# Loading a streamed matrix from two issuing engines, even buffer slots from SyncE and odd ones from ScalarE

## The chip, the cores and the metric

One core of a Trainium2 chip runs the kernel. The metric is the device time of one execution in microseconds, the median of three runs. Single precision (4 bytes) throughout. The engines are TensorE (PE, and PEld for its weight loads), VectorE (DVE), ScalarE (ACT), GpSimd (POOL) and SyncE (SP). A name with a q behind it, as SPq, is the engine's own sequencer at such work as issuing a DMA.

## The reference

The input is a matrix adj of 8192 x 8192, features x of 8192 x 64 and random numbers u of 8192 x 64:

```python
keep = (u >= 0.1).astype(x.dtype)
x_drop = x * keep / (1.0 - 0.1)
h = x + jnp.matmul(adj, x_drop)
m = jnp.mean(h, axis=-1, keepdims=True)
v = jnp.var(h, axis=-1, keepdims=True)
out = (h - m) / jnp.sqrt(v + 1e-5)
```

The matrix has 268 MB and is read once; everything else is small (x and u have 2 MB each, and so has the output).

## The kernel before

**Tiling.** The host lays the matrix out, transposed, in pieces of 1 MB. The 8192 output rows are cut in 16 chunks of 512 (`COLS`), and each chunk's sum over 8192 nodes in 16 pieces. A piece is 128 partitions by 4 blocks (`PB`) by 512 columns, 8 KB in each partition. There are 16 slots in SBUF (`SLOTS`, the tensors `piece0` to `piece15`), and piece s of every chunk goes to slot s, so that a slot is used again one chunk later. The last chunk is cut in two narrow half chunks (`NARROW`) of 256 columns and 8 pieces each, from a tensor of its own, `adj_last`; its pieces have 8 blocks of 256 columns, again 1 MB. The last piece of all is loaded in two halves (`TAIL_PARTS`).

**TensorE** (`products`, line 139) multiplies each block by the 64 columns of dropped and centred features for it (`xdrop`), even blocks to the upper and odd blocks to the lower half of a PSUM accumulator, of which there are two, used by turns. It takes the pieces strictly in order, and waits for each by the semaphore of its slot, `piece_in[s]`. After a piece it raises `piece_used` by one. After the first piece of the next chunk it folds the finished chunk (`fold_rows`, line 154): small products with a stacked identity matrix that add the two halves and turn the result to rows on partitions.

**SyncE** issues all loads of the matrix (lines 99 to 119): 16 for the first chunk without a wait, then, in a hardware loop over chunks, one per slot, each behind a wait until the piece that was in the slot is used (line 109); the last chunk's at lines 111 to 119.

**ScalarE** issues the loads of x and u in quarters (line 205, 8 DMAs of 512 KB). Then for each chunk its `step` waits for the chunk's last piece to be used, copies the accumulator to SBUF (line 215; TensorE's fold waits for `sums_copied`), takes the square root of the variance (line 218), and issues the store of the finished rows (line 222).

**VectorE** first makes `xdrop` and the centred x from the quarters of x and u, and for each chunk adds x to the folded sums (line 277), squares, sums, takes the reciprocal of the root and scales (lines 281 to 292). It waits for a store of two chunks back before it writes `rows` again (`stored[i]`).

**DMA queues.** In the trace queue 1 carries what SyncE issues, and queue 10 what ScalarE issues.

Of the kernel before, what the change touches and what calls it, by code (L numbers as in the profile page):

```python
# [18 lines left out]
CHUNKS = N // COLS  # L19
J = COLS // P  # L20
SLOTS = 16
# [14 lines left out]
def graph_layernorm(nc, x, adj, adj_last, u, out):  # L36
# [6 lines left out]
    with ctx:  # L43
        def sb(name, shape):
            return ctx.enter_context(nc.sbuf_tensor(name, shape, fp32))
# [4 lines left out]
        def sem(name):  # L50
            return ctx.enter_context(nc.semaphore(name))

        pieces = [sb(f"piece{s}", [P, PB, COLS]) for s in range(SLOTS)]
# [16 lines left out]
        last_parts = [(sum(TAIL_PARTS[:n]), TAIL_PARTS[n]) for n in range(len(TAIL_PARTS))]  # L70

        narrow = [piece[:, :, :].rearrange("p b i -> p (b i)").rearrange("p (b i) -> p b i", i=LAST_COLS)
                  for piece in pieces]

        part_in = [sem(f"part_in{n}") for n in range(len(TAIL_PARTS))]
        piece_in = [sem(f"piece_in{s}") for s in range(SLOTS)]
        x_in = [sem(f"x_in{q}") for q in range(XQ)]
        piece_used = sem("piece_used")
# [17 lines left out]

        block = ctx.enter_context(nc.Block())

        @block.sync
        def _(sp):  # L100
            def load(c, s):
                sp.dma_start(pieces[s][:, :, :], adj[c * SLOTS + s, :, :, :]).then_inc(piece_in[s], 16)  # L102

            for s in range(SLOTS):
                load(0, s)
            with sp.Fori(1, CHUNKS - 1) as c:  # L106
                for s in range(SLOTS):

                    sp.wait_ge(piece_used, c * SLOTS + (s + 1 - SLOTS))  # L109
                    load(c, s)  # L110
            for s in range(SLOTS):

                sp.wait_ge(piece_used, (CHUNKS - 2) * SLOTS + s + 1)
                if s < SLOTS - 1:
                    sp.dma_start(narrow[s], adj_last[s, :, :, :]).then_inc(piece_in[s], 16)
                else:
                    for n, (b, size) in enumerate(last_parts):
                        sp.dma_start(narrow[s][:, b:b + size, :],
                                     adj_last[s, :, b:b + size, :]).then_inc(part_in[n], 16)

        @block.gpsimd
        def _(pool):
# [77 lines left out]
        @block.scalar  # L200
        def _(act):

            for q in range(XQ):
                for dst, src in ((x_sb, x), (u_sb, u)):
                    act.dma_start(dst[:, q * XB:q * XB + XB, :], src[:, q * XB:q * XB + XB, :]).then_inc(x_in[q], 16)

            act.wait_ge(eps_ready, 1)

            def step(c, i, used, block0, again=True, nj=J):

                act.wait_ge(piece_used, used)
                if again:

                    act.wait_ge(folded_ready, c - 1)
                nc.scalar.copy(sums_T[:, i, 0:nj * P], acc[i][:, 0:nj * P]).then_inc(sums_copied, 1)  # L215

                act.wait_ge(var_ready, c + 1)
                nc.scalar.activation(std[:, 0:nj], square_sum[:, 0:nj], ACT.Sqrt, bias=eps[:, :],  # L218
                                     scale=1.0 / D).then_inc(std_ready, 1)

                act.wait_ge(rows_ready, c + 1)
                act.dma_start(out[:, bass.ds(block0, nj), :], rows[:, i, 0:nj, :]).then_inc(stored[i], 16)

            def wide(c, i, again=True):
                step(c, i, c * SLOTS + SLOTS, c * J, again)

            wide(0, 0, again=False)
            wide(1, 1, again=False)
            with act.Fori(1, (CHUNKS - 2) // 2) as t:
                for i in range(2):  # L230
                    wide(t * 2 + i, i)
            wide(CHUNKS - 2, 0)
            for m in range(NARROW):
                c = CHUNKS - 1 + m
                used = (CHUNKS - 1) * SLOTS + (m + 1) * LAST_SLOTS
                if c == FINAL:
                    used += len(TAIL_PARTS) - 1
                step(c, c % 2, used, NB - J + m * LAST_J, nj=LAST_J)

            for i in range(2):  # L240
                act.wait_ge(stored[i], 16 * ((FINAL + 2 - i) // 2))
# [89 lines left out]
```

## Time and profile before

| | |
|---|---|
| runs, us | 664.34, 664.60, 664.64; median 664.6 |
| profiled execution: its span, us | 662.4 |
| median less that span, us | 2.2 |
| granted TensorE clock, mean | 0.999 |
| DMA | 274.88 MB, mean 415 GB/s over the span |
| TensorE, matmuls | busy 512.4 us, 77% |
| VectorE | busy 54.9 us, 8% |
| ScalarE | busy 17.1 us, 3% |

The span is that of the instructions of the profiled execution, and all times in the views count from its start; what the device does ahead and behind lies in the last difference. Busy time of an engine leaves out its DMA issues, branches and waits. A DMA share is the mean of the core's 16 DMA engines; it can come out a little over 1, since it sums the times of packets. The page gives a group of instructions by line, engine and operation, with the tile that it writes before the arrow and those that it reads behind it.

### The profile page before, as it was taken

Reading aid. Unit: us, or ns where it says so; the run is one execution under the profiler, and the core shown is the slowest. Engines: PE = TensorE matmul, PEld = TensorE weight load, DVE = VectorE, ACT = ScalarE, POOL = GpSimd, SP = SyncE. Lnnn points to the kernel's source line nnn. Section 1 sums busy time; section 2 is a strip of 40 time slices with the busy share of each in tenths; the row PEclk is TensorE's granted clock in tenths of the full one; section 3 lists DMA queues with packets and bytes.
Section 4 is the critical chain, followed back from the end, with each engine's and each line's share of the span. In section 5 each row is a group of like instructions: output and inputs, shape, how many; then the busy total and the mean of one; then the engine's idle time right before and its main releaser. Section 6 shows DMA issues by size and latency. Waiting matters only on the chain.

```text
span 662.4 us, 5938 instructions
## 1 busy us (share of the span) xinstructions
PE 512.4 (77%) x2304; PEld 150.5 (23%) x2304; DVE 54.9 (8%) x105; ACT 17.1 (3%) x36; POOL 0.9 (0%) x8
## 2 busy tenths in 40 slices
PE   0877778787877878778787887878778787788886
PEld 0222122121211212112122221222122221221443
DVE  2471001010000101001010010101001010010100
ACT  0002000000000000000000000000000000000000
POOL 0000000000000000000000000000000000000000
PEclk9999999999999999999999999999999999999999
DMA  8999999999999999999999999999999999999995
GB/s 344 419 422 420 423 421 422 422 421 422 422 423 423 421 423 422 422 423 423 421 422 424 421 423 422 423 422 422 423 421 423 423 421 423 423 421 422 419 423 225
DMA packets 40617, 274.88 MB, mean 415 GB/s; under 512 B 4512, under 2 KB 6688, under 8 KB 7968
## 3 DMA queue, kind: packets, MB, share of 16 engines
q1 hardware_dynamic: 37008, 268.45, 97.4%
q10 hardware_dynamic: 3600, 6.29, 2.5%
q8 instruction: 7, 0.11, 0.1%
q14 instruction: 2, 0.02, 0.0%
HBM read 272.63 MB, written 2.10 MB: 415 GB/s over the span
## 4 chain that ended last, share of the span: by engine, by line
DMA 65%; SPq 28%; PE 5%; issue 2%; DVE 0%; ACT 0%; DVEq 0%
DMA piece<-adj 57%; SPq L102 28%; DMA piece<-adj_last 8%; PE acc L139 5%; SPq L109 0%; PE folded L154 0%; ACT sums_T L215 0%; ACT std L218 0%; DVE squares L281 0%; DVE y L277 0%; DVE square_sum L284 0%; DVE rows L292 0%; DVE rstd L287 0%; SPq L106 0%; DVEq L291 0%
## 5 line engine op out<-in xcount | busy, mean ns | idle before, releaser
L139 PE MATMUL acc<-piece,xdrop 128*64 128x512 f32 (+1 forms) x2176 | 496.7, 580 | 145.6 <-DMA piece<-adj 120.8
L139 PEld LDWEIGHTS acc<-piece,xdrop 128*64 128x64 f32 x2176 | 134.9, 136 | 494.7 <-DMA piece<-adj 311.7
L277 DVE SCALAR_TENSOR_TENSOR y<-folded,x_sb 128x256 f32<-128x256 f32 (+1 forms) x17 | 7.0, 409 | 573.1 <-PE folded L154 573.1
L215 ACT COPY sums_T<-acc 128x512 f32<-128x512 f32 (+1 forms) x17 | 9.5, 560 | 516.7 <-PE acc L139 516.6
L154 PEld LDWEIGHTS folded<-fold,sums_T 128*128 128x128 f32 x128 | 15.6, 191 | 13.1 <-issue 11.3
L154 PE MATMUL folded<-fold,sums_T 128*128 128x64 f32 x128 | 17.9, 281 | 0.5 <-ACT sums_T L215 0.5
L292 DVE TENSOR_TENSOR rows<-y,rstd 128x256 f32<-128x256 f32 (+1 forms) x17 | 7.0, 410 | 1.6
L281 DVE TENSOR_TENSOR squares<-y 128x256 f32<-128x256 f32 (+1 forms) x17 | 7.0, 409 | 0.6
L284 DVE TENSOR_REDUCE square_sum<-squares 128x4 f32<-128x256 f32 (+1 forms) x17 | 6.9, 404 | 0.6
L218 ACT ACTIVATE std<-square_sum,eps 128x4 f32<-128x4 f32 (+1 forms) x17 | 5.1, 297 | 68.9 <-DVE square_sum L284 68.9
L262 DVE SCALAR_TENSOR_TENSOR u_sb<-u_sb,x_sb 128x1024 f32<-128x1024 f32 x4 | 4.9, 1226 | 23.0 <-DMA u_sb<-u 23.0
L255 DVE SCALAR_TENSOR_TENSOR x_sb<-node_sum,x_sb 128x1024 f32<-128x1024 f32 x4 | 4.9, 1225 | 0.1
L255 DVE SCALAR_TENSOR_TENSOR xdrop<-node_sum,u_sb 128x1024 f32<-128x1024 f32 x4 | 4.9, 1225 | 0.1
L251 DVE TENSOR_REDUCE node_sum<-u_sb 128x16 f32<-128x1024 f32 x4 | 4.9, 1220 | 0.1
L251 DVE TENSOR_REDUCE node_sum<-x_sb 128x16 f32<-128x1024 f32 x4 | 4.8, 1212 | 0.0
L287 DVE RECIPROCAL rstd<-std 128x4 f32<-128x4 f32 (+1 forms) x17 | 3.0, 177 | 6.2 <-ACT std L218 6.2
L215 ACT ACT_TABLE_LOAD x1 | 1.3, 1283 | 57.1 <-PE acc L139 57.1
L218 ACT ACT_TABLE_LOAD x1 | 1.3, 1283 | 0.0
L126 POOL TENSOR_SCALAR_AFFINE_SELECT fold<-fold 128x64 f32<-128x64 f32 x1 | 0.2, 239 | 0.2 <-POOL fold L124 0.2
L129 POOL TENSOR_SCALAR_AFFINE_SELECT fold<-fold 128x64 f32<-128x64 f32 x1 | 0.2, 238 | 0.1
L124 POOL MEMSET fold<- 128x64 f32 x1 | 0.2, 151 | 0.0
L314 POOL MEMSET const-bfloat16-1.0<- 128x1 bf16 x1 | 0.1, 101 | 0.0
(4 smaller groups left out, 0.4 us busy)
## 6 DMA issues: line engine op xcount, KB each, us to landing
piece<-adj SPq DMA_DIRECT2D x240, 1024.0 KB, 27.1
piece<-adj_last SPq DMA_DIRECT2D x15, 1024.0 KB, 27.4
x_sb<-x ACTq DMA_DIRECT2D x4, 512.0 KB, 16.9
u_sb<-u ACTq DMA_DIRECT2D x4, 512.0 KB, 20.2
out<-rows ACTq DMA_DIRECT2D x15, 128.0 KB, 7.0
piece<-adj_last SPq DMA_DIRECT2D x2, 512.0 KB, 26.0
out<-rows ACTq DMA_DIRECT2D x2, 64.0 KB, 4.8
```

Of the source, the lines that this page charges most:

```text
L102: sp.dma_start(pieces[s][:, :, :], adj[c * SLOTS + s, :, :, :]).then_inc(piece_in[s], 16)
L139: last = nc.tensor.matmul(acc[i][D * h:D * h + D, 0:cols], xdrop[:, k, :], piece[:, b, :], start=(k < 2), stop=(k >= NB - 2))
L154: last = nc.tensor.matmul(folded[i][:, j, :], sums_T[:, i, j * P:j * P + P], fold[:, :], start=True, stop=True)
L215: nc.scalar.copy(sums_T[:, i, 0:nj * P], acc[i][:, 0:nj * P]).then_inc(sums_copied, 1)
L218: nc.scalar.activation(std[:, 0:nj], square_sum[:, 0:nj], ACT.Sqrt, bias=eps[:, :], scale=1.0 / D).then_inc(std_ready, 1)
L251: nc.vector.reduce_sum(node_sum[:, which, quarter(q)], in_[:, quarter(q), :], AX_X).then_inc(node_sum_ready, 1)
L255: nc.vector.scalar_tensor_tensor(out=out[:, quarter(q), :], in0=sums, scalar=-1.0 / D, in1=in_[:, quarter(q), :], op0=ALU.mult, op1=ALU.ad ...
L262: nc.vector.scalar_tensor_tensor(out=u_sb[:, quarter(q), :], in0=u_sb[:, quarter(q), :], scalar=P_DROP, in1=x_sb[:, quarter(q), :], op0=AL ...
L277: nc.vector.scalar_tensor_tensor(out=y[:, i, 0:nj, :], in0=folded[i][:, 0:nj, :], scalar=1.0 / (1.0 - P_DROP), in1=x_sb[:, bass.ds(block0, ...
L281: nc.vector.tensor_tensor(squares[:, 0:nj, :], y[:, i, 0:nj, :], y[:, i, 0:nj, :], ALU.mult).then_inc(squares_ready, 1)
L284: nc.vector.reduce_sum(square_sum[:, 0:nj], squares[:, 0:nj, :], AX_X).then_inc(var_ready, 1)
L292: nc.vector.tensor_tensor(rows[:, i, 0:nj, :], y[:, i, 0:nj, :], per_row(rstd), ALU.mult).then_inc(rows_ready, 1)
```

## The change

The functions that issue a load and a load of the last chunk now take the engine as an argument. SyncE's loops go over slots 0, 2, 4, ... 14, and ScalarE issues the loads of slots 1, 3, ... 15: those of the first chunk behind the loads of x and u, those of chunk c + 1 (`refill`) ahead of the step of chunk c, and those of the last chunk ahead of the step of the chunk before it. Pieces, slots, semaphores and what each load waits for are unchanged; so are TensorE's and VectorE's programs.

```diff
--- before.py
+++ after.py
@@ -96,27 +96,29 @@
 
         block = ctx.enter_context(nc.Block())
 
+        def load(eng, c, s):
+            eng.dma_start(pieces[s][:, :, :], adj[c * SLOTS + s, :, :, :]).then_inc(piece_in[s], 16)
+
+        def load_last(eng, s):
+            eng.wait_ge(piece_used, (CHUNKS - 2) * SLOTS + s + 1)
+            if s < SLOTS - 1:
+                eng.dma_start(narrow[s], adj_last[s, :, :, :]).then_inc(piece_in[s], 16)
+            else:
+                for n, (b, size) in enumerate(last_parts):
+                    eng.dma_start(narrow[s][:, b:b + size, :],
+                                  adj_last[s, :, b:b + size, :]).then_inc(part_in[n], 16)
+
+
         @block.sync
         def _(sp):
-            def load(c, s):
-                sp.dma_start(pieces[s][:, :, :], adj[c * SLOTS + s, :, :, :]).then_inc(piece_in[s], 16)
-
-            for s in range(SLOTS):
-                load(0, s)
+            for s in range(0, SLOTS, 2):
+                load(sp, 0, s)
             with sp.Fori(1, CHUNKS - 1) as c:
-                for s in range(SLOTS):
-
+                for s in range(0, SLOTS, 2):
                     sp.wait_ge(piece_used, c * SLOTS + (s + 1 - SLOTS))
-                    load(c, s)
-            for s in range(SLOTS):
-
-                sp.wait_ge(piece_used, (CHUNKS - 2) * SLOTS + s + 1)
-                if s < SLOTS - 1:
-                    sp.dma_start(narrow[s], adj_last[s, :, :, :]).then_inc(piece_in[s], 16)
-                else:
-                    for n, (b, size) in enumerate(last_parts):
-                        sp.dma_start(narrow[s][:, b:b + size, :],
-                                     adj_last[s, :, b:b + size, :]).then_inc(part_in[n], 16)
+                    load(sp, c, s)
+            for s in range(0, SLOTS, 2):
+                load_last(sp, s)
 
         @block.gpsimd
         def _(pool):
@@ -204,7 +206,15 @@
                 for dst, src in ((x_sb, x), (u_sb, u)):
                     act.dma_start(dst[:, q * XB:q * XB + XB, :], src[:, q * XB:q * XB + XB, :]).then_inc(x_in[q], 16)
 
+            for s in range(1, SLOTS, 2):
+                load(act, 0, s)
             act.wait_ge(eps_ready, 1)
+
+            def refill(c):
+                for s in range(1, SLOTS, 2):
+
+                    act.wait_ge(piece_used, c * SLOTS + (s + 1 - SLOTS))
+                    load(act, c, s)
 
             def step(c, i, used, block0, again=True, nj=J):
 
@@ -224,11 +234,16 @@
             def wide(c, i, again=True):
                 step(c, i, c * SLOTS + SLOTS, c * J, again)
 
+            refill(1)
             wide(0, 0, again=False)
+            refill(2)
             wide(1, 1, again=False)
             with act.Fori(1, (CHUNKS - 2) // 2) as t:
                 for i in range(2):
+                    refill(t * 2 + i + 1)
                     wide(t * 2 + i, i)
+            for s in range(1, SLOTS, 2):
+                load_last(act, s)
             wide(CHUNKS - 2, 0)
             for m in range(NARROW):
                 c = CHUNKS - 1 + m
```

How the change moves the issues. On ScalarE, at the program's start, where it issues x and u and comes to the first chunk's step, there stood before:

```order
L205 DMA x_sb<-x 128x1024
L205 DMA u_sb<-u 128x1024
L215 ACT_TABLE_LOAD [waits piece_used]
L215 COPY sums_T<-acc 128x512 [waits eps_ready]
L218 ACT_TABLE_LOAD
L218 ACTIVATE std<-square_sum,eps 128x4 [waits var_ready]
L222 DMA out<-rows 128x256 [waits rows_ready]
```

and now there stands:

```order
L207 DMA x_sb<-x 128x1024
L207 DMA u_sb<-u 128x1024
L100 DMA piece<-adj 128x2048 x8
L100 DMA piece<-adj 128x2048 [waits piece_used,eps_ready]
L100 DMA piece<-adj 128x2048 [waits piece_used] x7
L225 ACT_TABLE_LOAD
L225 COPY sums_T<-acc 128x512 [waits piece_used]
L228 ACT_TABLE_LOAD
L228 ACTIVATE std<-square_sum,eps 128x4 [waits var_ready]
L232 DMA out<-rows 128x256 [waits rows_ready]
```

Eight loads of the first chunk come behind the last quarter of u, and eight refills, each with a wait for TensorE, ahead of the first copy. In the loop over chunks ScalarE had this for a chunk (the second of a turn's two):

```order
L211 ISA
L215 COPY sums_T<-acc 128x512 [waits folded_ready,piece_used]
L217 REGISTER_ALU
L218 ACTIVATE std<-square_sum,eps 128x4 [waits var_ready]
L222 ISA [waits rows_ready]
L222 DMA out<-rows 128x256
```

and now it has this, of which the first rows are the last two of the eight refills (six pairs like them stand ahead):

```order
L100 ISA [waits piece_used]
L100 DMA piece<-adj 128x2048
L100 ISA [waits piece_used]
L100 DMA piece<-adj 128x2048
L221 REGISTER_ALU
L225 COPY sums_T<-acc 128x512 [waits folded_ready,piece_used]
L228 ACTIVATE std<-square_sum,eps 128x4 [waits var_ready]
L232 ISA [waits rows_ready]
L232 DMA out<-rows 128x256
```

The copy, the square root and the store follow the refill of slot 15, and the store is issued behind all eight odd loads of the next chunk.

## Rows read from the trace of the kernel before

**Rows 1.** The page: busy time by engine, and DMA by queue.

```profile
PE 512.4 (77%) x2304; PEld 150.5 (23%) x2304; DVE 54.9 (8%) x105; ACT 17.1 (3%) x36; POOL 0.9 (0%) x8
...
q1 hardware_dynamic: 37008, 268.45, 97.4%
q10 hardware_dynamic: 3600, 6.29, 2.5%
```

**Rows 2.** Windows: stretch, length, busy time by engine, clock, DMA share, GB/s.

```profile
57.60:655.60 598.00, 478.17 (x2159) 140.42 (x2161) 29.43 (x80) 15.97 (x34) 0.00 (x0) 1.00 1.01 421
```

**Rows 3.** Timeline of TensorE, two pieces of mid-run, then two without a wait.

```profile
208.03 1.94 PE L139 MATMUL acc<-piece,xdrop 128*64 128x512 f32 x8 [0.55 <-DMA piece<-adj]
...
210.51 1.94 PE L139 MATMUL acc<-piece,xdrop 128*64 128x512 f32 x8 [0.55 <-DMA piece<-adj]
...
621.39 3.92 PE L139 MATMUL acc<-piece,xdrop 128*64 128x256 f32 x32
```

**Rows 4.** SyncE's issues at line 102: first nine, later ones; and the chain's shares.

```profile
L102 SPq DMA_DIRECT2D piece<-adj x9: 381/469/531, 0.7 to 4.8; - x9
...
L102 SPq DMA_DIRECT2D piece<-adj x224: 332/1922/7137, 27.5 to 588.5; - x112
...
DMA to landing us min/median/max: 25.8/27.1/31.8
...
DMA piece<-adj 57%; SPq L102 28%; DMA piece<-adj_last 8%; PE acc L139 5%; SPq L109 0%; PE folded L154 0%; ACT sums_T L215 0%; ACT std L218 0%; DVE squares L281 0%; DVE y L277 0%; DVE square_sum L284 0%; DVE rows L292 0%; DVE rstd L287 0%; SPq L106 0%; DVEq L291 0%
```

**Rows 5.** Line 222, the stores.

```profile
L222 ACTq DMA_DIRECT2D out<-rows x17: 338/343/379, 63.1 to 660.4; - x17
...
DMA to landing us min/median/max: 1.6/7.0/8.1
```

**Rows 6.** Timeline of a chunk's end, ScalarE's copy to its store.

```profile
217.53 0.58 ACT L215 COPY sums_T<-acc 128x512 f32<-128x512 f32 x1 [34.83 <-PE acc L139]
...
223.67 0.34 ACTq L222 DMA_DIRECT2D out<-rows  x1
```

**Rows 7.** DMA queues from 8 to 34 us, then two windows (columns as rows 2).

```profile
DMA packets 1992, 10.95 MB, mean 421 GB/s; under 512 B 224, under 2 KB 224, under 8 KB 1088
...
q1 hardware_dynamic: 1016, 7.41, 68.1%
q10 hardware_dynamic: 976, 3.54, 33.8%
...
8.00:16.00 8.00, 0.55 (x2) 0.29 (x4) 3.67 (x3) 0.00 (x0) 0.00 (x0) 1.00 1.02 426
16.00:24.00 8.00, 8.00 (x32) 2.44 (x30) 3.67 (x3) 0.00 (x0) 0.00 (x0) 1.00 1.02 418
```

**Rows 8.** Timeline of the start: TensorE's pieces 5 to 7, VectorE's last wait for u.

```profile
26.56 1.94 PE L139 MATMUL acc<-piece,xdrop 128*64 128x512 f32 x8 [0.56 <-DMA piece<-adj]
...
30.32 1.94 PE L139 MATMUL acc<-piece,xdrop 128*64 128x512 f32 x8 [1.82 <-DMA piece<-adj]
...
34.09 1.94 PE L139 MATMUL acc<-piece,xdrop 128*64 128x512 f32 x8 [1.83 <-DMA piece<-adj]
34.25 1.23 DVE L262 SCALAR_TENSOR_TENSOR u_sb<-u_sb,x_sb 128x1024 f32<-128x1024 f32 x1 [3.79 <-DMA u_sb<-u]
```

**Rows 9.** The end: timeline of TensorE, then windows (columns as rows 2).

```profile
640.52 0.66 PE L154 MATMUL folded<-fold,sums_T 128*128 128x64 f32 x4
...
641.11 1.95 PE L139 MATMUL acc<-piece,xdrop 128*64 128x256 f32 x16
...
653.60 3.67 PE L139 MATMUL acc<-piece,xdrop 128*64 128x256 f32 x32 [0.55 <-DMA piece<-adj_last]
...
654.00:655.00 1.00, 1.00 (x14) 0.64 (x12) 0.00 (x0) 0.00 (x0) 0.00 (x0) 1.00 0.59 242
655.00:656.00 1.00, 1.00 (x12) 0.67 (x10) 0.00 (x0) 0.00 (x0) 0.00 (x0) 1.00 0.15 61
656.00:657.00 1.00, 1.00 (x12) 0.57 (x8) 0.00 (x0) 0.00 (x0) 0.00 (x0) 1.00 0.00 0
```

## The prediction

> **What bounds the kernel now.** I read the page's counts first: TensorE is busy for 77% of the span, and queue 1 alone, which carries the matrix, takes 97.4% of the 16 engines' time [rows 1]. The windows confirm a plateau: from 57.6 to 655.6 us the DMA share is 1.01 at 421 GB/s [rows 2]. A piece of 1 MB thus lands every 2.48 to 2.49 us, and the timeline of the steady state shows TensorE starting once per 2.48 us, working 1.94 us and waiting some 0.55 us for DMA [rows 3]. Two pieces behind each other take 3.92 us [rows 3], so TensorE needs 1.96 us a piece, a fifth less than the loads take. The chain of waits puts 28% on SyncE's issues [rows 4], which looks like a gain to be had from a second issuing engine. It isn't: an issue takes 0.47 us while the ring is fresh, 1.92 us in the median later and up to 7.1 us [rows 4]. The later ones are so long because the ring is full (from issue to landing 27.1 us, almost eleven pieces), and the engines behind it are never idle. The share is back-pressure, not cost. The bytes are the bound: 655 us of loading, and then 7 us for the last sums.
>
> **What is moved, and what it costs.** SyncE keeps 128 piece loads, ScalarE gets 128 (the last one in two halves, so 129 issues). Bytes, sizes and semaphores stay.
> - *SyncE's issues:* 128 fewer. What hid them was the full ring; gain 0.
> - *ScalarE's issues:* 129 by 0.34 us (a store's issue) to 0.5 us (an early load's) [rows 4, 5]. ScalarE works 17.1 us of 662 [rows 1], so it has room. Three places matter. At a chunk's end the load of slot 15 is issued ahead of the copy that TensorE's fold waits for; the fold comes after one more piece of 1.96 us, the copy takes 0.58 us, so 0.5 us more is covered. During ScalarE's step (copy at 217.53 to store at 223.67 us, 6.1 us) [rows 6] slot 1 comes free some 1 us before ScalarE is back to refill it; seven other odd loads are pending, so no DMA engine notices. And in the first 25 us ScalarE may be held by its own full ring (8 inputs and 8 pieces against some 9 issues that SyncE makes at once [rows 4]); its first copy is due at 58 us. Cost 0 for all three, if the odd ring always holds work.
> - *Stores:* 17, now queued in the ring behind up to 8 odd pieces. They land after 7.0 us now [rows 5] and would take some 35 to 40 us. Their buffer is wanted again two chunks (32 pieces, 80 us) later: cost 0, with 40 us to spare. The last two are issued when no load is left, or wait for loads that TensorE waits for too.
> - *The order of landing:* this is the term that counts. One ring delivers the pieces in the order in which TensorE wants them. Two rings share the engines. In what proportion, the start shows, where x and u are on ScalarE's ring beside pieces on SyncE's: from 8 to 34 us queue 1 moved 1016 packets and queue 10 moved 976 [rows 7]. So the engines alternate packet by packet, whatever is wanted first.
>
> **The head start of the even pieces.** Queue 10 carries x and u first; the last quarter of u is used at 34.25 us [rows 8]. In that time SyncE's ring lands 8 pieces (the eighth is started at 34.09 us). Now they are pieces 0 to 7, then they will be 0, 2, ... 14. Piece 1 is behind u and lands at 34.2 + 2.5 = 36.7 us if alone, at 39 us beside slot 0's reload. TensorE, which has done only piece 0 by then, is done with pieces 1 and 2 at 43 us, and only then does SyncE issue the next even load, whose data flow at about 44.5 us (a small store with nothing beside it takes 1.6 us from issue to landing [rows 5]). From 34.1 to 44.5 us the engines move 10.4/2.49 = 4.2 pieces, one of them even. So the evens stand at 9, the odds at 3.2: almost **6 ahead**. From then on both rings hold work and each gets half, so the gap stays: TensorE waits for an odd piece, uses it and the even one behind it, and both slots are refilled. Each store adds to it: its 9 packets (128 rows and 16 semaphore writes over 16 engines) take 9 turns of queue 10, in which queue 1 moves up to 9 of its own, a piece. What limits the gap is the slots: SyncE owns 8, and when 7 even pieces lie unused its ring has one load or none, and the odd ring takes the rest. I therefore take **k = 7** odd pieces still to land when the last even one has; bounds 4 (the start's 6 less two made up in gaps) and 8 (all the odd slots).
>
> **What this costs, and where.** Nothing before the end: total traffic is unchanged and the engines stay busy. At the end, TensorE can no longer hide its own time. DMA ends at about 655.4 us (61 GB/s in the window from 655 to 656, none after) [rows 9]; the last k odd pieces land 2.49 us apart, each bringing 2 pieces of work, 3.92 us. So TensorE is the bound from the first of them. With k = 7: first at 655.4 - 6 x 2.49 = 640.5 us; 13 pieces x 1.96 = 25.5 us; the fold of the chunk before inside them 0.6 us (640.52 to 641.11) [rows 9]; end of products 666.6 us. In the profile before they end at 653.60 + 3.67 = 657.3 us. Added: **9.3 us**. The same sum gives 4.4 us for k = 4 (no fold inside), 7.8 for 6, and 10.6 for 8. What follows the last product (5.1 us, 657.3 to 662.4) is the same.
>
> The profiled execution spans 662.4 us, the median of the runs is 664.6, so 2.2 us lie around the span. With 9.3 us added the span is 671.7 and the time 673.9 us.
>
> **A rate that no row shows.** How fast the engines go with large packets on both rings for 620 us the trace doesn't show. With 4 KB beside 8 KB packets it gives 426 and 418 GB/s in two windows of 8 us [rows 7], 421 over the long stretch alone [rows 2]. The bounds are -1.2% and +0.7% of 655 us: -7.7 and +4.7 us. I take 0: the mean from 8 to 34 us, with both rings in use, is 421 GB/s too [rows 7], and the share is at 1.01 to 1.02 in either case.
>
> **Rivals.**
> - *No change, 664.6 us.* The gap closes: each time SyncE's ring runs empty the odd ring has the engines alone. If that happened in most of the 15 chunks the pieces would land in pairs, k at 0 or 1, and the sum gives 655.4 + 1.96 = 657.4, 0.1 us more. For it: 8 odd loads stand against 1 or 2 even ones. Against: they alternate one to one, so a ring with one load gets as much as one with eight. Beside it stands a rule of the Trainium skill ("DMA: Bandwidth & Descriptors", section "Rules for kernel authors"): spreading DMAs over issuing engines for bandwidth doesn't help, since all run on the same 16 engines, and saves only the sequencer's issue time. By that rule, with issue time hidden, the sum would be 664.6 us. It speaks of throughput; the rows on which my sum rests are about order. 0.12.
> - *Faster, 657 to 661 us.* While an engine closes one ring's load it already fetches from the other, and the rate of 426 GB/s [rows 7] holds throughout: -7.7 us. With k at 0 or 1 that gives 657.0 us, with k = 4 661.3, and with 6 or more no gain is left. It decides from 1.4% of rate (9.3/655) with k = 7, that is from 427 GB/s. Against: the share leaves no gap to fill. 0.08.
> - *Slower still, 678 us and over.* Alternating between two distant places in the matrix costs rate: 418 GB/s gives 4.7 us, together 678.6. Or ScalarE, held by a full ring or its step, lets the odd ring run dry once a chunk; each of 15 times 0.3 us would be 4.5 us. 0.12.
> - *The forecast, k from 4 to 8:* 669.0 to 675.2 us. 0.68.
>
> **How the numbers follow.** Forecast 673.9 us, its own range 669 to 675. The range for 8 in 10 takes in the case of no change below and the lower half of the worse case above: 664.4 to 678.0. What a measurement can tell from no change is 0.2%, 1.3 us. Chances: faster 0.08, same 0.12, slower 0.80.
>
> **What would show it.** Right: the last product starts at about 665 us, with DMA share at 1 until about 655 us and near 0 for the 10 us after; TensorE busy without a wait for the last 25 us; in mid-run its waits for DMA come once for two pieces, about 1 us each; landing times fall apart, some 5 to 8 us from SyncE's ring and over 30 from ScalarE's, stores among them; no SyncE issue over 1 us; the first copy at about 70 us and not 58. Wrong: DMA busy to the end (then the rate fell); TensorE waiting once per piece (then the order was kept and k is small); gaps in the DMA row at chunk borders (then ScalarE's place in the loop costs).

## The result, and the profile after

The changed kernel takes 673.09 us in the median (671.4 to 673.49), the kernel before 664.49 us. The ratio is 1.0125, interval 1.0111 to 1.0139: slower by 8.6 us. The profiled execution spans 671.7 us.

The page of the changed kernel first: the two queues, the chain's shares by engine, and the issues with their size and median time to landing. It answers to [rows 1, 4, 5].

```profile
q10 hardware_dynamic: 22176, 140.52, 50.5%
q1 hardware_dynamic: 18432, 134.23, 48.0%
...
DMA 82%; PE 16%; ACTq 1%; DVE 0%; ACT 0%; issue 0%; DVEq 0%
...
piece<-adj SPq DMA_DIRECT2D x120, 1024.0 KB, 12.3
piece<-adj ACTq DMA_DIRECT2D x120, 1024.0 KB, 37.2
...
out<-rows ACTq DMA_DIRECT2D x15, 128.0 KB, 34.7
```

The matrix is now on both queues in equal parts: 134.23 MB on queue 1, and the same on queue 10 (140.52 less the 6.29 MB of x, u and output that were there [rows 1]). SyncE's 28% are gone from the chain, and nothing was won: the chain is now 82% DMA and 16% TensorE, where TensorE had 5% [rows 4]. An even piece lands 12.3 us after its issue, an odd one 37.2, a store 34.7 instead of 7.0.

The start, TensorE's and ScalarE's rows of the timeline, against [rows 8]:

```profile
15.60 3.68 PE L141 MATMUL acc<-piece,xdrop 128*64 128x512 f32 x8 [15.60 <-DVE xdrop L270]
...
39.36 30.64 PE L141 MATMUL acc<-piece,xdrop 128*64 128x512 f32 x128 [20.08 <-DMA piece<-adj]
...
70.00 0.58 ACT L225 COPY sums_T<-acc 128x512 f32<-128x512 f32 x1
```

TensorE does piece 0, waits 20.08 us for piece 1, and has work for the rest of the chunk; the first copy comes at 70.0 us, where it came at 58.4. That delay costs nothing by itself: the DMA share stays at 1.01 to 1.02. The queues in two stretches, packets first: from 8 to 34 us, and from 34 to 44.5 us:

```profile
q1 hardware_dynamic: 994, 7.23, 66.5%
q10 hardware_dynamic: 999, 3.70, 35.2%
...
q10 hardware_dynamic: 486, 3.59, 82.0%
q1 hardware_dynamic: 121, 0.86, 19.7%
```

Up to 34 us the engines alternate, 994 packets against 999. Then queue 10 moves 486 packets, 3.4 odd pieces, while SyncE's ring has less than one to move.

A chunk's end in mid-run, TensorE's timeline:

```profile
184.42 3.65 PE L141 MATMUL acc<-piece,xdrop 128*64 128x512 f32 x16 [1.32 <-DMA piece<-adj]
189.37 3.65 PE L141 MATMUL acc<-piece,xdrop 128*64 128x512 f32 x16 [1.29 <-DMA piece<-adj]
192.95 1.10 PE L156 MATMUL folded<-fold,sums_T 128*128 128x64 f32 x8
197.13 20.12 PE L141 MATMUL acc<-piece,xdrop 128*64 128x512 f32 x80 [3.07 <-DMA piece<-adj]
```

Inside a chunk TensorE starts on an odd piece every 4.95 us and finds the even one behind it landed: two pieces, one wait of 1.3 us. At the chunk's end the next odd piece comes 7.76 us after the last, with a wait of 3.07 us: the store has taken its turns on ScalarE's ring. The next ten pieces take 20.12 us, 2.01 each; a piece behind another adds 1.71 us elsewhere (3.65 us for two, less the 1.94 us of one alone [rows 3]).

The end, TensorE's timeline, then windows with the columns of [rows 2], against [rows 9]:

```profile
629.16 3.66 PE L141 MATMUL acc<-piece,xdrop 128*64 128x512 f32 x24 [1.29 <-DMA piece<-adj]
...
636.89 16.88 PE L141 MATMUL acc<-piece,xdrop 128*64 128x256 f32 x128 [3.03 <-DMA piece<-adj_last]
...
654.29 12.31 PE L141 MATMUL acc<-piece,xdrop 128*64 128x256 f32 x112
```

```profile
634.00:636.00 2.00, 0.00 (x0) 0.00 (x0) 1.46 (x5) 0.30 (x1) 0.00 (x0) 0.97 1.01 422
636.00:638.00 2.00, 1.11 (x6) 0.73 (x8) 0.31 (x1) 0.00 (x0) 0.00 (x0) 0.50 1.00 418
...
640.00:642.00 2.00, 2.00 (x12) 1.12 (x10) 0.00 (x0) 0.00 (x0) 0.00 (x0) 0.50 1.02 422
...
654.00:656.00 2.00, 2.00 (x20) 1.42 (x20) 1.04 (x4) 0.29 (x1) 0.00 (x0) 1.00 0.32 123
```

From piece 241 on (636.89 us) TensorE has everything it needs, and works 29.7 us without a wait for DMA. DMA is done just before 656 us, as before; the last product ends at 666.6 us, 9.3 us later than in the kernel before [rows 9]. The column before the DMA share is the granted clock: 0.50, so 1.2 GHz and not 2.4, from 636 to 642 us. It fell inside the wait of 3.03 us, about 1 us before the wait ended (the window up to 636 us still has 0.97). Pieces are counted from 0 through the whole matrix: 240 is the first of the last chunk, and the odd numbers are ScalarE's. The eight pieces from 636.89 us take 16.88 us, the seven from 654.29 us, at the full clock, 12.31.

SyncE's issues and its wait, and ScalarE's issues of odd pieces (minimum, median, maximum in ns):

```profile
L100 SPq DMA_DIRECT2D piece<-adj x120: 332/333/533, 0.7 to 589.9; - x120
L100 ACTq DMA_DIRECT2D piece<-adj x120: 334/344/3269, 5.0 to 593.1; - x120
...
SPq L100 <- PE acc L141: 517.5, 112, 26.1
```

### The profile page after: what moved, and what is told of

It reads as the page before. It is cut to its first block, busy times and chain, and to the rows that moved or that the text cites. A ratio compares the mean times of both kernels' runs of the same rounds, so it can differ in the third digit from the quotient of the medians.

```text
span 671.7 us, 5882 instructions
## 1 busy us (share of the span) xinstructions
PE 508.3 (76%) x2304; PEld 171.2 (25%) x2304; DVE 54.8 (8%) x105; ACT 17.1 (3%) x36; POOL 0.9 (0%) x8
## 3 DMA queue, kind: packets, MB, share of 16 engines
q10 hardware_dynamic: 22176, 140.52, 50.5%
q1 hardware_dynamic: 18432, 134.23, 48.0%
## 4 chain that ended last, share of the span: by engine, by line
DMA 82%; PE 16%; ACTq 1%; DVE 0%; ACT 0%; issue 0%; DVEq 0%
DMA piece<-adj 77%; PE acc L141 15%; DMA piece<-adj_last 5%; ACTq L207 1%; PE folded L156 0%; ACT L225 0%; ACTq L100 0%; ACT sums_T L225 0%; DVE y L292 0%; DVE squares L296 0%; DVE rows L307 0%; DVE square_sum L299 0%; ACT std L228 0%; DVE rstd L302 0%; ACTq L232 0%
## 5 line engine op out<-in xcount | busy, mean ns | idle before, releaser
L141 PE MATMUL acc<-piece,xdrop 128*64 128x512 f32 (+1 forms) x2176 | 491.6, 604 | 158.4 <-DMA piece<-adj 139.7
L141 PEld LDWEIGHTS acc<-piece,xdrop 128*64 128x64 f32 x2176 | 155.6, 144 | 482.6 <-issue 246.1
## 6 DMA issues: line engine op xcount, KB each, us to landing
piece<-adj SPq DMA_DIRECT2D x120, 1024.0 KB, 12.3
piece<-adj ACTq DMA_DIRECT2D x120, 1024.0 KB, 37.2
out<-rows ACTq DMA_DIRECT2D x15, 128.0 KB, 34.7
```

The lines of the kernel that those rows point to most:

```text
L141: last = nc.tensor.matmul(acc[i][D * h:D * h + D, 0:cols], xdrop[:, k, :], piece[:, b, :], start=(k < 2), stop=(k >= NB - 2))
```

## The experiments

Three theories were set against each other. A: the head start of the even pieces costs the time, at the end. B: as A, but the stores also push the odd ring back until the slots set the limit. C: ScalarE as an issuing engine, or two rings as such, cost it.

**x on SyncE's ring.** The head start is taken away, the stores stay.

```diff
+            for q in range(XQ):
+                sp.dma_start(x_sb[:, q * XB:q * XB + XB, :], x[:, q * XB:q * XB + XB, :]).then_inc(x_in[q], 16)
             for s in range(0, SLOTS, 2):
                 load(sp, 0, s)
...
             for q in range(XQ):
-                for dst, src in ((x_sb, x), (u_sb, u)):
-                    act.dma_start(dst[:, q * XB:q * XB + XB, :], src[:, q * XB:q * XB + XB, :]).then_inc(x_in[q], 16)
+                act.dma_start(u_sb[:, q * XB:q * XB + XB, :], u[:, q * XB:q * XB + XB, :]).then_inc(x_in[q], 16)
```

> x goes to SyncE's ring and u stays on ScalarE's, so that both rings carry 2 MB first and no head start is left; the stores stay on ScalarE's ring. Theory A, the head start alone makes the even pieces land ahead: the gap stays near 0, the end costs 1 to 3 us, 665.5 to 667.5 us. Theory B, each store makes the odd ring lose some 9 turns (2.8 us at a chunk's end in the trace): the gap starts at 0, grows by about a piece with each of 15 stores, reaches the limit of the slots by chunk 7 or 8, and the end costs what it costs in the changed kernel, 672 to 674 us; landing of SyncE's early loads about as long as of ScalarE's. Theory C, the order doesn't matter and ScalarE as an issuing engine costs: 673 us, with no difference in the landing times from the changed kernel.

671.45 us (671.17 to 672.94), ratio 1.0110 (1.0095 to 1.0126). The pieces' landing times, for loads issued from 60 to 100 us, then for those from 340 to 420 us:

```profile
piece<-adj SPq DMA_DIRECT2D x8, 1024.0 KB, 36.1
piece<-adj ACTq DMA_DIRECT2D x8, 1024.0 KB, 40.1
...
piece<-adj ACTq DMA_DIRECT2D x16, 1024.0 KB, 37.0
piece<-adj SPq DMA_DIRECT2D x16, 1024.0 KB, 9.2
```

The rings start almost level, and by the middle of the run the even loads land in 9.2 us and the odd ones in 37.0, so the stores alone rebuild the gap. Then it stops growing: in the changed kernel the even loads take 21.2 us from 60 to 100 us, 11.3 from 180 to 260 and 11.5 from 500 to 580. The time is 0.5 us below the bottom of B's range and far from A's.

**Stores from GpSimd.** The head start stays; the 17 stores go to a third queue.

```diff
+            for c in range(FINAL + 1):
+                nj = LAST_J if c >= CHUNKS - 1 else J
+                block0 = c * J if c < CHUNKS else NB - LAST_J
+                pool.wait_ge(rows_ready, c + 1)
+                nc.gpsimd.dma_start(out[:, block0:block0 + nj, :], rows[:, c % 2, 0:nj, :]).then_inc(stored[c % 2], 16)
...
-                act.wait_ge(rows_ready, c + 1)
-                act.dma_start(out[:, bass.ds(block0, nj), :], rows[:, i, 0:nj, :]).then_inc(stored[i], 16)
```

> The changed kernel with its 17 stores issued by GpSimd on a third queue; the head start stays. Theory A: the same gap as in the changed kernel, 672 to 674 us. Theory B: the gap stays at the 5 to 6 pieces that the head start made instead of 7 or 8, and no odd piece is 2.8 us late at a chunk's end, so that TensorE's wait there is about 0.3 us and not 3.0, and its clock is granted in full all through: 1.5 us less for the gap and 3 us less for the clock, 668 to 670 us. Theory C: 673 us, or more for GpSimd's slower issues.

670.29 us (669.79 to 670.63), ratio 1.0087 (1.0073 to 1.0101), mean clock 0.998. TensorE's timeline at the last full chunk's end:

```profile
630.70 3.67 PE L146 MATMUL acc<-piece,xdrop 128*64 128x256 f32 x32 [0.27 <-DMA piece<-adj_last]
...
645.90 3.67 PE L146 MATMUL acc<-piece,xdrop 128*64 128x256 f32 x32 [1.32 <-DMA piece<-adj_last]
...
650.10 12.31 PE L146 MATMUL acc<-piece,xdrop 128*64 128x256 f32 x112
```

The wait behind the fold is 0.27 us and not 3.03, the clock stays, and TensorE waits for DMA until 645.9 us: 9 pieces are left then, so 5 odd ones, the head start's gap. It doesn't grow: the even loads take 22.2 us from 60 to 100 us and 22.5 us from 500 to 580. So B's mechanism, 0.3 us above its range. A part of the time is neither gap nor clock: the products end at 650.10 + 12.31 = 662.4 us and the span at 668.6, so 6.2 us follow the last product, where 5.1 us follow it in the kernel before and in the changed one. The 1.1 us more come with the last store from GpSimd, and none of the theories had counted them.

**Both.** x on SyncE's ring and stores from GpSimd (the two diffs above together); all odd loads are ScalarE's.

> Both at once: x on SyncE's ring, stores from GpSimd; all odd loads are still ScalarE's. Theories A and B: the rings land side by side with a gap of 0 or 1, TensorE has two or three pieces to do after the last landing instead of one: 665.5 to 667.5 us. Theory C, ScalarE's issues or two rings as such cost: still 672 us or more.

665.94 us (665.65 to 666.12), ratio 1.0022 (1.0013 to 1.0031). Issues and the last products:

```profile
piece<-adj SPq DMA_DIRECT2D x120, 1024.0 KB, 37.9
piece<-adj ACTq DMA_DIRECT2D x120, 1024.0 KB, 36.8
...
650.63 7.40 PE L148 MATMUL acc<-piece,xdrop 128*64 128x256 f32 x64 [1.61 <-DMA piece<-adj_last]
```

The landing times are equal, so the rings run side by side. C is out: ScalarE issues as many loads as in the changed kernel, on as many rings, and 7.1 of the 8.6 us are gone. Of the 1.5 us that are left, some are order: the last four pieces (7.40 us) are done in one stretch that begins at 650.63 us and ends at 658.0, where before the last such stretch has two and ends at 657.3 [rows 9]. That is 0.8 us. The rest is the store from GpSimd: the profiled execution spans 664.2 us, so 6.2 us follow the last product here too, and not 5.1.

**The last chunk in order.** All its loads from SyncE.

```diff
-            for s in range(0, SLOTS, 2):
+            for s in range(SLOTS):
                 load_last(sp, s)
...
-            for s in range(1, SLOTS, 2):
-                load_last(act, s)
```

> The changed kernel with all 17 loads of the last chunk issued in order by SyncE; ScalarE issues none of them. If the gap costs only through the order of the last 16 pieces, the time falls back to 665 us. If what counts is the 7 to 8 landed pieces that TensorE has still to work off when the last odd piece of the chunk before lands (16 x 1.71 us of products plus folds against 8 or 9 x 2.49 us of loads still to come), the order comes too late, TensorE stays the bound to the end, and the time stays at 671 to 674 us. Theory C: no change either, 673 us; the run of the last two chunks tells it apart.

669.97 us (668.98 to 670.21), ratio 1.0078 (1.0065 to 1.0092), 3.1 us below the changed kernel and 1 us below the range. TensorE's timeline:

```profile
631.81 3.66 PE L141 MATMUL acc<-piece,xdrop 128*64 128x512 f32 x24 [1.28 <-DMA piece<-adj]
...
636.43 14.03 PE L141 MATMUL acc<-piece,xdrop 128*64 128x256 f32 x128
...
650.99 12.31 PE L141 MATMUL acc<-piece,xdrop 128*64 128x256 f32 x112
```

TensorE does work without a wait to the end, from 631.8 us, as expected: ordering the last 16 pieces comes too late. What the expectation missed is the clock: piece 241 now comes in order, the wait of 3.03 us is gone, and eight pieces take 14.03 us and not 16.88. In this execution the products from piece 241 on begin at 636.43 us, near the 636.89 of the changed kernel, so the 2.85 us are most of the difference.

**The last two chunks in order.** SyncE issues all loads of chunk 14 too.

```diff
-            with sp.Fori(1, CHUNKS - 1) as c:
+            with sp.Fori(1, CHUNKS - 2) as c:
...
+            for s in range(SLOTS):
+                sp.wait_ge(piece_used, (CHUNKS - 3) * SLOTS + s + 1)
+                load(sp, CHUNKS - 2, s)
-            for s in range(0, SLOTS, 2):
+            for s in range(SLOTS):
                 load_last(sp, s)
...
-            with act.Fori(1, (CHUNKS - 2) // 2) as t:
+            with act.Fori(1, (CHUNKS - 2) // 2 - 1) as t:
                 for i in range(2):
                     refill(t * 2 + i + 1)
                     wide(t * 2 + i, i)
+            refill(CHUNKS - 3)
+            wide(CHUNKS - 4, 0)
+            wide(CHUNKS - 3, 1)
-            for s in range(1, SLOTS, 2):
-                load_last(act, s)
             wide(CHUNKS - 2, 0)
```

> The changed kernel with the loads of the last two chunks (32 pieces) issued in order by SyncE, 12 chunks and a bit still split as in the change. Order theories (A and B): TensorE enters the last 32 pieces with 7 to 8 landed ones in hand, gains 0.78 us on the loads with each piece (2.49 less 1.71), has caught up after 10 to 18 of them, and the end is that of the kernel before: 664.5 to 666 us. Theory C (ScalarE as issuing engine or two rings as such cost): it saves only the share of the split loads that is taken away, 1/8 of 8.6 us: 672 us.

664.29 us (664.12 to 664.47), ratio 0.9997 (0.9988 to 1.0006): the kernel before. TensorE's timeline:

```profile
604.58 19.49 PE L144 MATMUL acc<-piece,xdrop 128*64 128x512 f32 x98
...
625.04 10.58 PE L144 MATMUL acc<-piece,xdrop 128*64 128x256 f32 x96
636.07 1.95 PE L144 MATMUL acc<-piece,xdrop 128*64 128x256 f32 x16 [0.45 <-DMA piece<-adj_last]
...
653.60 3.67 PE L144 MATMUL acc<-piece,xdrop 128*64 128x256 f32 x32 [0.54 <-DMA piece<-adj_last]
```

TensorE works through its stock until about 636 us, then waits for each piece as before, and the last row stands at the same 653.60 us as in [rows 9]. For 14 of 16 chunks this kernel is split as in the change, with the same low clock in mid-run (mean 0.956), and none of it costs anything.

**A filler for the clock.** 24 products into a PSUM tile that nobody reads, in the wait behind the fold; the rest is the changed kernel.

```diff
                         fold_rows(c - 1, 1 - i, nj=LAST_J if m else J)
+                        if m == 0:
+                            for b in range(24):
+                                h = b % 2
+                                nc.tensor.matmul(spare[D * h:D * h + D, :], xdrop[:, b, :],
+                                                 narrow[0][:, b % LAST_PB, :], start=True, stop=True)
```

> The changed kernel with 24 products of 256 columns added on TensorE into a PSUM tile that nobody reads, behind the fold of the chunk before the last, where it waits 3.03 us for an odd piece and its granted clock then is 0.5 until 642.7 us. If the low clock is what makes the next 8 pieces take 16.9 us instead of 13.9, the clock stays at 1 there and the time falls by about 3 us, to 669.5 to 670.5 us, with more work in the kernel. If the clock in that stretch costs nothing (TensorE waiting for odd pieces anyway): 673 us, or up to 0.3 us more.

674.04 us (672.36 to 674.79), ratio 1.0135 (1.0120 to 1.0151): no gain. The timeline shows why:

```profile
631.13 3.66 PE L142 MATMUL acc<-piece,xdrop 128*64 128x512 f32 x24 [1.29 <-DMA piece<-adj]
...
635.76 5.40 PE L204 MATMUL spare<-piece,xdrop 128*64 128x256 f32 x48
640.99 13.98 PE L142 MATMUL acc<-piece,xdrop 128*64 128x256 f32 x128
```

The clock stayed up (1.00 in every window from 630 to 656 us) and the eight pieces took 13.98 us, but the filler took 5.2 us (635.76 to 640.99) where 3.0 were idle. Also, piece 239 came 2.0 us later in this execution (631.13 against 629.16 us), ahead of anything that the filler could touch.

**Half the filler.** The same with 12 products.

```diff
-                            for b in range(24):
+                            for b in range(12):
```

> As the run with 24 added products, but with 12: those 24 took 5.2 us where TensorE had only 3.03 us to wait, so that the 2.9 us which the full clock gave back (8 pieces in 13.98 us against 16.88) were spent on the filler. 12 take 2.6 us and fit the wait. If the low clock costs what the traces say, the next 8 pieces take about 14 us at a granted clock of 1, and the time is 2.5 to 3 us below the changed kernel's 673.1: 670 to 671 us. If the filler helped nothing (the gain of 2.9 us was an accident of where the odd pieces landed): 673 us.

671.28 us (671.06 to 671.74), ratio 1.0101 (1.0086 to 1.0117). Timeline, and a window with its clock:

```profile
630.25 3.66 PE L142 MATMUL acc<-piece,xdrop 128*64 128x512 f32 x24 [1.30 <-DMA piece<-adj]
...
634.87 2.81 PE L204 MATMUL spare<-piece,xdrop 128*64 128x256 f32 x24
637.98 14.03 PE L142 MATMUL acc<-piece,xdrop 128*64 128x256 f32 x128 [0.30 <-DMA piece<-adj_last]
...
638.00:640.00 2.00, 2.00 (x20) 1.35 (x22) 0.00 (x0) 0.00 (x0) 0.00 (x0) 1.00 0.99 414
```

1.8 us below the changed kernel with more work in it, and 0.3 us above the range. The medians alone don't prove a gain, since the changed kernel's own times reach from 671.4 to 673.49 us and this one's from 671.06 to 671.74; the traces show what the clock gives back. The eight pieces are 2.85 us faster; in this execution the odd piece before them came 1.1 us later (630.25 against 629.16 us), which takes up part of it. So the low clock at the end is worth 2.85 us of TensorE's time, and some 2 to 3 us of the kernel's.

**Stores from SyncE.** The head start stays; now the even ring carries the stores, behind its eight loads of a chunk.

```diff
+            def store(c, i, block0, nj=J):
+                sp.wait_ge(rows_ready, c + 1)
+                sp.dma_start(out[:, bass.ds(block0, nj), :], rows[:, i, 0:nj, :]).then_inc(stored[i], 16)
...
+                    chunk(t * 2 + i + 1)
+                    store(t * 2 + i, i, (t * 2 + i) * J)
...
-                act.wait_ge(rows_ready, c + 1)
-                act.dma_start(out[:, bass.ds(block0, nj), :], rows[:, i, 0:nj, :]).then_inc(stored[i], 16)
```

Here `chunk(c)` is SyncE's row of eight even loads.

> The changed kernel with its stores issued by SyncE behind its even loads; the head start of the even pieces stays. Theory B: now the even ring loses 9 turns with each store, the gap of 6 shrinks by about one per chunk, is 0 near chunk 7 and turns over; at the end the odd pieces are 5 to 7 ahead, SyncE's late loads take over 30 us to land and ScalarE's some 10, and the end costs 7 to 9 us again, 671 to 674 us. Theory A: the even pieces stay 6 ahead, the landing times stay as in the changed kernel (12 us on SyncE's, 37 on ScalarE's), 673 us. Theory C: the stores don't matter, 673 us. The time hardly tells them apart, the landing times and the queue that is last do.

673.00 us (670.85 to 674.29), ratio 1.0117 (1.0102 to 1.0133). Issues of the last chunk and TensorE's last waits:

```profile
piece<-adj_last SPq DMA_DIRECT2D x8, 1024.0 KB, 35.0
piece<-adj_last ACTq DMA_DIRECT2D x7, 1024.0 KB, 15.5
...
625.57 3.65 PE L156 MATMUL acc<-piece,xdrop 128*64 128x512 f32 x16 [1.27 <-DMA piece<-adj]
633.42 3.68 PE L156 MATMUL acc<-piece,xdrop 128*64 128x256 f32 x16 [4.20 <-DMA piece<-adj_last]
```

At the end the even loads take 35.0 us and the odd ones 15.5: the gap has turned over, as B says and neither A nor C does. TensorE now waits 4.2 us for an even piece behind the store, and the piece then takes 3.68 us and not 1.95: here too the clock has fallen (0.50 in the windows from 634 to 642 us). The turn came earlier than expected, not near chunk 7: from 180 to 260 us (chunks 4 to 6) the even loads already take 40.3 us and the odd ones 35.3. The time is the same, the sides are exchanged.

**Only the last two chunks split.** The reverse of the run above: SyncE issues everything in order up to chunk 13, ScalarE the odd loads of chunks 14 and 15 alone.

```diff
-            with sp.Fori(1, CHUNKS - 1) as c:
-                for s in range(0, SLOTS, 2):
+            with sp.Fori(1, CHUNKS - 2) as c:
+                for s in range(SLOTS):
...
+            for s in range(0, SLOTS, 2):
+                sp.wait_ge(piece_used, (CHUNKS - 3) * SLOTS + s + 1)
+                load(sp, CHUNKS - 2, s)
...
-                    refill(t * 2 + i + 1)
...
+            wide(CHUNKS - 4, 0)
+            refill(CHUNKS - 2)
+            wide(CHUNKS - 3, 1)
```

> The reverse of the run with the last two chunks in order: all loads from SyncE in order up to chunk 13, and only the last 32 pieces split between SyncE and ScalarE. The end is split as in the changed kernel, but there is no x and u ahead of the odd loads and only two stores (chunks 13 and 14). Order theory: the gap at the end is what the head start and the stores made of it, so it stays at 0 to 2 here: 665.5 to 667.5 us. If the split of the last loads as such costs the 8.6 us, whatever lies ahead: 672 to 674 us.

669.09 us (668.22 to 669.70), ratio 1.0066 (1.0052 to 1.0080): between the two expectations. Issues:

```profile
piece<-adj ACTq DMA_DIRECT2D x8, 1024.0 KB, 9.5
piece<-adj_last SPq DMA_DIRECT2D x8, 1024.0 KB, 33.9
piece<-adj_last ACTq DMA_DIRECT2D x7, 1024.0 KB, 17.7
```

I expected a level start, and overlooked the ring that SyncE hands over with. It holds some ten pieces in order (27.1 us from issue to landing in the kernel before [rows 4], at 2.49 us a piece), while ScalarE's is empty, so the odd pieces overtake: they land in 9.5 us in chunk 14, the even loads of the last chunk in 33.9. It is the head start again, with another cause and the other sign, and it costs 4.6 us.

## Why the prediction held, and where a step of it failed

- **The bound** held: DMA at 422 GB/s and a share of 1.01 from 100 to 600 us, as in the kernel before, its end just before 656 us in both kernels. A rate of 418 or 426 GB/s for two rings did not come.
- **Issue time** held: SyncE's issues fell from 1.92 to 0.33 us in the median, it waits 517.5 us for used pieces instead, and the end did not move by that. ScalarE's issues cost nothing (the runs with both edits, and with the last two chunks in order). The rule of the Trainium skill on spreading DMAs ("DMA: Bandwidth & Descriptors", section "Rules for kernel authors") says that it doesn't help bandwidth and only saves the time of issuing. The traces agree on bandwidth, 422 GB/s on two rings and on one. They don't agree that issue time is all that changes: the order of landing changed too, and the time rose by 8.6 us.
- **The alternation** held: 994 to 999 packets. The same page of the Trainium skill ("DMA: Bandwidth & Descriptors", section "Queues, rings and completion order") says that each engine goes round robin between its queue rows, packet by packet; the trace agrees, with these counts.
- **The head start** held almost to the number: piece 1 at 39.4 us (forecast 39), 3.4 odd pieces and 0.8 of an even one to 44.5 us (3.2 and 1). **The stores' turns** held: 7.76 less 4.95 is 2.8 us, nine turns of 0.31 us, and moved to the other ring they turn the gap over.
- **The gap at the end** was sized one low: TensorE was the bound from the eighth last odd piece, 636.9 us, not from the seventh, 640.5: 3.6 us earlier.
- **TensorE's time for a piece failed.** I took 1.96 us from a row of two pieces "without a wait". That row merges two stretches, since the second piece had to wait for its load; the weight load ahead of it shows the wait:

```profile
623.36 1.49 PEld L139 LDWEIGHTS acc<-piece,xdrop 128*64 128x64 f32 x16 [0.48 <-DMA piece<-adj_last]
```

[Rows 9] had two pieces in 3.67 us, and the true step behind another piece is 1.71 to 1.73 us (3.65 - 1.94; 12.31 us for seven). At the full clock the last fifteen pieces and the fold take 14.03 + 0.6 + 12.31 = 26.9 us, little more than the 26.1 that I had for thirteen.

- **The clock was missed altogether.** The sum had no term for it, and took every piece at the full clock. I had looked for waits as a cost, not for what a wait of 3 us does to the next 6 us. At the end it took 2.85 us (16.88 against 14.03 for eight pieces).

So the end of the products came at 666.6 us, as forecast, by luck, from errors that cancel: 640.5 - 3.6 + 26.9 + 2.85 = 666.65. The mechanism of the order was right, with three sizes off: -3.6, +0.8 and +2.85 us, the last of them for a mechanism that the prediction didn't have. Among the signs, the landing time of even pieces was forecast at 5 to 8 us and is 12.3: two or three are under way in mid-run, not one. The other signs are there: no SyncE issue above 0.53 us, the first copy at 70 us, stores at 34.7 us, one wait for two pieces (1.3 us, forecast 1).

How the 8.6 us divide: with both causes of the gap removed 1.5 remain; the head start alone (stores on a third queue) costs 5.8; in both figures some 1.1 us is the last store from GpSimd, so the order costs about 4.7 with the head start alone and less than 1 without either cause. The stores alone (x on SyncE's ring) cost 7.0, the clock in it. The two don't add. The prediction's reason, that SyncE's eight slots limit the gap, fits with the landing times, which stop changing; no run has another number of slots.

What stays open is why the changed kernel's own times spread over 2 us, where the kernel before's spread over 0.3. Executions differ in where the last odd piece lands: piece 239 is begun at 629.16, 631.13 and 630.25 us in the changed kernel and the two with fillers, whose programs are the same up to there. No run ties that to the time, and the mean clock doesn't follow it: 671.4 us at 0.949, 673.49 us at 0.950.

## What to carry to other kernels

Two rings into one pool of buffers destroy the order of landing: the engines give each ring its turns, whatever the consumer needs first, and any extra traffic on one ring, inputs ahead of it or stores among it, becomes a lead of the other, up to a limit, which here fits with the eight slots that it owns. In mid-run that is free while DMA is the bound; it is paid at the end, in the stock of landed pieces that the consumer has still to work off, so the last stretch must be loaded in order, and early enough to catch up (here 32 pieces, 664.29 us; 16 were too few, 669.97 us). And an issue that takes long because its ring is full is no cost to be removed.

## What the runs showed of the hardware

- A wait of 3.0 us behind 1.1 us of small folds brought TensorE's granted clock to 0.50 before it ended, and the clock stayed there for 6 us (636 to 642 us); waits of 1.3 us between stretches of 3.65 us did not. The Trainium skill ("TensorE: Matmul & The Clock Gate", section "Part 1: The HAM clock gate") tells of a gate with two levels that falls when TensorE has been idle and rises when it has been busy; the trace agrees, with 0.50 and 1.00. Products that nobody reads, put in the wait, kept the level at 1.00, and the eight pieces behind them took 14.03 us and not 16.88.
- A store of 128 KB costs the ring it is on as many turns as a load of 1 MB: queue 1 moved 37008 packets in 257 DMAs and queue 10 moved 3600 in 25 [rows 1], 144 for each DMA of either size. With a busy ring beside it, that is 2.8 us for the pieces behind it.
- SyncE's ring took nine loads of 1 MB at once before an issue was held [rows 4], and the two rings hold theirs separately: in the changed kernel's first 25 us SyncE's nine issues took at most 0.53 us each, while ScalarE's eight loads of the matrix, behind eight of x and u, took 3.23 us in the median.
